# Moving the softmax's subtraction from GpSimd to VectorE and the running sum from VectorE to TensorE

## What was changed

`sub` moves from GpSimd to VectorE and works in place in `gated`; the buffers `e_sub` go. The running sum leaves VectorE: TensorE multiplies the z rows with an upper triangle of ones (`up_to`), where it transposed them, so that bank 7 holds the sums over the tokens of the group; `means` adds the sum of the groups before (`carry`) and divides in one instruction. The moments of z move from the end of VectorE's round to just behind the moments of v, and GpSimd's root for them likewise; `invert` moves ahead. On TensorE `weigh`, the softmax's sums, moves from behind the fourth logits to ahead of the third, and the first `turn_e` ahead of the fourth `add`.

```diff
         def _(eng):                              # gpsimd
+            eng.memset(up_to[:, :], 1.0).then_inc(s["rooted"], 1)
+            eng.wait_ge(s["rooted"], 1 + SEED)
+            eng.affine_select(out=up_to[:, 0:P], in_=up_to[:, 0:P], compare_op=ALU.is_ge, fill=0.0,
+                              base=0, pattern=[[1, P]], channel_multiplier=-1)
...
-            def sub(i, q, j):
-                eng.wait_ge(s["max_ready"], tile(i, q, j))
-                eng.wait_ge(s["eT_ready"], tile(i, q, j) - 2)
-                eng.tensor_tensor(e_sub[j % 2][:, :, :], gated[j][:, :, :],
-                                  over(running[j % 2][:, :, K - 1], 2, KP), ALU.subtract).then_inc(s["sub_ready"], 1)
...
                 if late:
                     scale_shift("v", g - 1)
+                if g + 2 in ALL:
+                    scale_shift("z", g + 2)
...
                 if late:
                     scale_shift("r", g - 1, 1)
                     number_rows(*row(g - 1), 1)
...
-                    sub(*row(g + 1), 0)             # and 1, 2, 3, between the scatters below
                 if old and late and g < NG:
-                    scatter(*row(g - 2), 1, range(4, 6))      # then 6, then 7
-                if g + 2 in ALL:
-                    scale_shift("z", g + 2)
+                    scatter(*row(g - 2), 1, range(4, 8))
...
             def means(chain, i, q):              # vector
                 p = q % 2
                 eng.wait_ge(s["zT_ready"], grp(i, q))
-                chain(eng.tensor_tensor_scan(cum[p][:, :], ones_f[:, :], bank[7][:, :],
-                                             0.0 if q == 0 else cum[1 - p][:, GN - 1:GN], ALU.mult, ALU.add))
+                past = 0.0 if q == 0 else carry[1 - p][:, 0:1]
+                if q + 1 < GPB:
+                    chain(eng.tensor_scalar(carry[p][:, :], bank[7][:, GN - 1:GN], past, None, ALU.add))
...
-                eng.tensor_tensor(ci[p][:, :], cum[p][:, :], inv_count[:, GN * q:GN * (q + 1)], ALU.mult)\
-                   .then_inc(s["ci_ready"], 1)
+                eng.scalar_tensor_tensor(ci[p][:, :], bank[7][:, :], past, inv_count[:, GN * q:GN * (q + 1)],
+                                         ALU.add, ALU.mult).then_inc(s["ci_ready"], 1)
...
+            def sub(i, q, j):
+                eng.wait_ge(s["max_ready"], tile(i, q, j))
+                eng.tensor_tensor(gated[j][:, :, :], gated[j][:, :, :],
+                                  over(running[j % 2][:, :, K - 1], 2, KP), ALU.subtract).then_inc(s["sub_ready"], 1)
...
                 if late:
                     v_moments(chain, *row(g - 1))
+                if ahead:
+                    eng.wait_ge(x_back[g + 2], 16)
+                    moments(chain, "z", at_x(g + 2), 1.0, LN_EPS)
                 if next_:
                     gate(*row(g + 1), 0)
...
                 if next_:
                     gate(*row(g + 1), 1)
                 if now:
+                    invert(*row(g))
+                if next_:
+                    sub(*row(g + 1), 0)
+                if now:
                     product(*row(g), 3)
                 if next_:
                     biggest(*row(g + 1), 1)
                     gate(*row(g + 1), 2)
+                    sub(*row(g + 1), 1)
                 if now:
                     product(*row(g), 4)
                 if next_:
                     biggest(*row(g + 1), 2)
                     gate(*row(g + 1), 3)
+                    sub(*row(g + 1), 2)
                 if now:
                     product(*row(g), 5)
                 if next_:
                     biggest(*row(g + 1), 3)
-                if now:
-                    invert(*row(g))
-                if ahead:
-                    eng.wait_ge(x_back[g + 2], 16)
-                    moments(chain, "z", at_x(g + 2), 1.0, LN_EPS)
+                if next_:
+                    sub(*row(g + 1), 3)
...
                 for j in range(GT):              # tensor, turn_z
-                    mm = eng.transpose(bank[7][:, P * j:P * (j + 1)], z[(i * GPB + q) % 3][:, j, :], ident[:, :])
+                    mm = eng.matmul(bank[7][:, P * j:GN], z[(i * GPB + q) % 3][:, j, :], up_to[:, 0:GN - P * j],
+                                    start=(j == 0), stop=(j == GT - 1))
...
                 if now:
                     add(*row(g), 1)
+                if now:
+                    weigh(*row(g))
                 if next_:
                     logit(*row(g + 1), 2)
...
                     logit(*row(g + 1), 3)
-                if now:
-                    weigh(*row(g))
+                if next_:
+                    turn_e(*row(g + 1), 0)
                 if now:
                     add(*row(g), 3)
-                if next_:
-                    turn_e(*row(g + 1), 0)
```

More of the change, by code:

```diff
@@ L81, in hybrid_block @@
         ones = sb("ones", [P, GN], bf16)
-        ones_f = sb("ones_f", [P, GN])
+        up_to = sb("up_to", [P, GN])
         same_head = sb("same_head", [P, H])
@@ L199, in hybrid_block @@
         z = [sb(f"z{n}", [P, GT, C]) for n in range(3)]
-        cum = two("cum", [P, GN])
+        carry = two("carry", [P, 1])
         ci = two("ci", [P, GN])
@@ L204, in hybrid_block @@
         running = two("running", [P, H, KP])
-        e_sub = conv_two("e_sub", [P, H, KP])
         eT = conv_two("eT", [P, 4, GN])
@@ L451, in _ @@
             seed(eng, "rstd_a", "rstd_r", "w_high", "w_split", "rstd_z",
-                 "x_biased", "ids_ready", "ids_copied", "sub_ready", "rstd_v", "x_shifted", "rooted")
+                 "x_biased", "ids_ready", "ids_copied", "rstd_v", "x_shifted", "rooted")
             eng.memset(ident[:, :], 0.0)
@@ L461, in _ @@
             eng.memset(ones[:, :], 1.0)
-            eng.memset(ones_f[:, :], 1.0)
+            eng.memset(up_to[:, :], 1.0).then_inc(s["rooted"], 1)
+            eng.wait_ge(s["rooted"], 1 + SEED)
+            eng.affine_select(out=up_to[:, 0:P], in_=up_to[:, 0:P], compare_op=ALU.is_ge, fill=0.0,
+                              base=0, pattern=[[1, P]], channel_multiplier=-1)
             eng.memset(minus_half[:, :], -0.5)
@@ L471, in _ @@
             eng.memset(unused[:, :, :], 0.0).then_inc(s["rooted"], 1)
-            eng.wait_ge(s["rooted"], 1 + SEED)
+            eng.wait_ge(s["rooted"], 2 + SEED)
             eng.iota(unused[:, :, ROW:ROW + 1], pattern=[[P, CT], [0, 1]], base=NT * P, channel_multiplier=1,
@@ L501, in scale_shift @@
                                   ALU.mult).then_inc(s[f"rstd_{norm}"], 1)
-            roots = [1]
+            roots = [2]
             def shift_x(i, q):
@@ L647, in _ @@
                     scatter(*row(g - 2), 1, range(6, 8))
-                if next_:
-                    sub(*row(g + 1), 0)
                 if old and late and g < NG:
-                    scatter(*row(g - 2), 1, range(4, 6))
[L652 to L661, removed]
-                if g + 2 in ALL:
-                    scale_shift("z", g + 2)
+                    scatter(*row(g - 2), 1, range(4, 8))
             settle(B - 1, 1)
@@ L859, in _ @@
                  "xbT_low", "hid_ready", "y_copied", "x_convolved", "var_z", "ci_ready", "gated_ready",
-                 "max_ready", "prod_ready", "inv_ready", "conv_ready", "var_v")
+                 "max_ready", "sub_ready", "prod_ready", "inv_ready", "conv_ready", "var_v")
             class Chain:
@@ L1172, in gate @@
                 eng.wait_ge(s["dyn_ready"], tile(i, q, j))
-                eng.wait_ge(s["sub_ready"], tile(i, q, j) - GT)
+                eng.wait_ge(s["eT_ready"], tile(i, q, j) - GT)
                 eng.scalar_tensor_tensor(gated[j][:, :, :], th[j % 2][:, :, :], 1.0,
@@ L1181, in biggest @@
                 eng.wait_ge(s["gated_ready"], tile(i, q, j))
-                eng.wait_ge(s["sub_ready"], tile(i, q, j) - 2)
                 eng.tensor_tensor_scan(running[j % 2][:, :, :].rearrange("p h k -> p (h k)"),
@@ L1504, in turn_e @@
                 eng.wait_ge(s["exp_ready"], tile(i, q, j) - 1)
-                rows = e_sub[j % 2][:, :, :].rearrange("p h k -> p (h k)")
+                rows = gated[j][:, :, :].rearrange("p h k -> p (h k)")
                 for g in range(4):
```

## The program it belongs to

```python
z = layernorm(x)
avg = cumsum(z, axis=1) / arange(1, l + 1)          # running mean over the tokens
ci = avg split into 16 heads of 8 channels
pc = ci @ W_pe + b_pe                                # 8 -> 2 x 31 per head
energy = stt + sigmoid(gate) * dyn                   # pc = (dyn, gate)
w = softmax(energy, axis=-1)                         # over 31 taps
out = sum over k of w[:, :, k] * padded_ci[:, k:k + l, :]
v = layernorm(out @ W_fc.T + z) * gamma + beta;  x = x + v
```

## Baseline

| what | value |
|---|---|
| median of 3 runs | 1015.4 us (1014.66 to 1021.26) |
| profiled execution, own time | 1013.07 us |
| its span | 1011.3 us |
| PE / PEld / DVE / ACT / POOL busy | 780.9 / 618.3 / 654.9 / 320.9 / 634.8 us |
| 590 to 626 us: PE / DVE / ACT / POOL busy | 31.07 / 34.71 / 8.90 / 27.01 us |
| `product`, line 1195 | x64, mean 2453 ns |
| `sub`, line 627, GpSimd | x32, mean 1306 ns |
| granted TensorE clock | 0.843 of full, mean of the span |

### Its profile

The page is one execution under the profiler, slowest core; times in us unless marked ns, Lnnn a source line. Parts: engine busy times, 40 slices in busy tenths (PEclk is TensorE's granted clock), DMA queues, the critical chain, the costliest instruction groups (busy, mean ns, idle before and its releaser), DMA issues. The chain is left out here.

```text
span 1011.3 us, 15729 instructions
## 1 busy us (share of the span) xinstructions
PE 780.9 (77%) x5256; PEld 618.3 (61%) x5264; DVE 654.9 (65%) x1544; ACT 320.9 (32%) x688; POOL 634.8 (63%) x508
## 2 busy tenths in 40 slices
PE   4767562499999993687887878768681599999993
PEld 3656451499999993332443434334241599999993
DVE  4777776457555542589999999999872245555541
ACT  1322110244444441313423324232221344444440
POOL 5236777168777775214566777677555468777874
PEclk9977555699999997779787977888765699999997
DMA  9993121245444434540422505144103244444434
GB/s 201 222 219 91 58 66 55 69 71 96 88 85 83 84 30 87 114 94 0 105 73 60 117 14 115 37 90 98 40 26 99 64 85 85 85 83 83 85 32 104
DMA packets 106242, 85.87 MB, mean 85 GB/s; under 512 B 12544, under 2 KB 89728, under 8 KB 106112
## 3 DMA queue, kind: packets, MB, share of 16 engines
q1 hardware_dynamic: 79040, 66.02, 27.7%
q0 software_dynamic: 27136, 19.02, 14.0%
HBM read 47.72 MB, written 39.39 MB: 86 GB/s over the span
## 5 line engine op out<-in xcount | busy, mean ns | idle before, releaser
L558 POOL DMA_INDIRECT resid<-yb,send_at x160 | 251.4, 1571 | 91.9 <-DVE yb L1073 48.5
L1393 PE MATMUL bank<-xbT_hi,w_lo 128*128 128x256 f32 x640 | 195.3, 305 | 5.1 <-DVE xbT_lo L1054 4.9
L1395 PE MATMUL bank<-xbT_hi,w_hi 128*128 128x256 f32 x640 | 181.8, 284 | 0.0
L1394 PE MATMUL bank<-xbT_lo,w_hi 128*128 128x256 f32 x640 | 181.7, 284 | 0.0
L1063 DVE TENSOR_TENSOR hid<-silu_g,bank 128x512 f32<-128x512 f32 x160 | 109.9, 687 | 93.4 <-PE bank L1395 66.8
L1195 DVE TENSOR_TENSOR arena_w<-taps,arena 128x2048 f32<-128x2048 f32 x64 | 156.8, 2453 | 10.1 <-PE bank L1535 4.9
L1418 PE MATMUL bank<-w_sb,hid 128*128 128x128 f32 x1280 | 155.6, 275 | 0.0
L729 ACT ACTIVATE silu_g<-bank 128x512 f32<-128x512 f32 x160 | 94.1, 588 | 177.1 <-PE bank L1395 177.0
L1418 PEld LDWEIGHTS bank<-w_sb,hid 128*128 128x128 f32 x1280 | 149.8, 192 | 0.0
L520 POOL DMA_INDIRECT slots<-xf,scatter_at x64 | 102.4, 1600 | 59.5 <-DVE scatter_at L1046 38.2
L1393 PEld LDWEIGHTS bank<-xbT_hi,w_lo 128*128 128x128 f32 x640 | 122.9, 192 | 7.3 <-DVE xbT_lo L1054 5.7
(11 more groups left out here) (172 smaller groups left out, 1237.7 us busy)
## 6 DMA issues: line engine op xcount, KB each, us to landing
taps<-ci_pad SPq DMA_DIRECT2D x56, 257.5 KB, 5.7
slots<-arena_w SPq DMA_DIRECT2D x16, 650.0 KB, 13.0
xb<-slots SPq DMA_DIRECT2D x16, 650.0 KB, 6.7
w_sb<-w12T SPq DMA_DIRECT2D x16, 512.0 KB, 3.9
w_sb<-w3T SPq DMA_DIRECT2D x16, 256.0 KB, 4.3
resid<-X SPq DMA_DIRECT2D x16, 256.0 KB, 2.3
resid<-yb,send_at POOLq DMA_INDIRECT x160, 3.3
taps<-ci_pad SPq DMA_DIRECT2D x8, 257.0 KB, 8.0
```

The lines of the kernel that those rows point to most:

```text
L558: eng.indirect_dma_start(resid[r], bass.IndirectOffsetOnAxis(send_at[b][:, t:t + 1], 0), yb[b][:, t, :], None, compute_op=ALU.add).then_in ...
L1393: eng.matmul(to, ws[1], xs[0], start=True, stop=False)
L1394: eng.matmul(to, ws[0], xs[1], start=False, stop=False)
L1395: return eng.matmul(to, ws[0], xs[0], start=False, stop=True)
```

## Expected

VectorE was taken to set the convolution's pace. Per group 2.6 - 1.1 - 1.5 - 1.3 = -1.3 us, -1.8 with a filled wait, about -14 us over seven and a half groups, kept as -12: 1003 us, range 990 to 1015.

## Timing with the edit

The kernel now needs 1.3% less time.

| | before | after |
|---|---|---|
| median | 1015.8 us (4 runs, 1014.66 to 1021.26) | 1003.41 us (4 runs, 997.97 to 1006.69) |
| ratio | | 0.9874, 95% interval 0.9841 to 0.9907 |
| profiled execution, own time / span | 1013.07 / 1011.3 us | 1005.55 / 1003.7 us |
| DVE / POOL busy | 654.9 / 634.8 us | 648.3 / 572.4 us |
| granted TensorE clock, mean | 0.843 | 0.855 |

The kernel is 1.3% faster. In the two profiled executions the convolution, from its first z moments (400.08 and 400.53 us) to the first row split of the second experts, fell from 395.0 to 385.0 us. Of these 10 us, 8.2 lie between the first and the last product.

The account below looks back on a forecast made before the run.

Parts of the forecast that it names:

- VectorE sets the pace: Convolution stage: VectorE, busy 34.71 of 36 us against TensorE's 31.07 and GpSimd's 27.01, bounds it; one group about every 43 us.
- The running sum frees 1.1 us of VectorE per group: VectorE, each group: the running sum over tokens, 1.27 us, gives way to a carry of an estimated 0.2 us.
- TensorE's longer products are mostly hidden: TensorE, each group: four transposes of 1.02 us become products of 2.5 us, +1.5 us, mostly hidden in nearly 5 us idle.
- The move of the subtraction nets about zero per group: VectorE, each group: four subtractions add 2.6 us; ending the collision with GpSimd saves 1.5 us (product) and 1.3 us (z moments).
- The sums ahead of the third logits delay those by under 4 us: TensorE: the earlier sums delay the third logits by under 4 us, ahead of a gate with about that much room.
- The rival: TensorE's longer chain delays VectorE at every gate, scatters keep products slow: about 1026 us; slower by over 1% given 0.10.

## Afterwards

### Why the number was right and the sum behind it was not

The prediction of 1003 us (990 to 1015) met 1003.41 us, a ratio of 0.9874 (0.9841 to 0.9907), and it met it by luck. The main cause of the gain, by the runs: the subtraction has left GpSimd, and the new orders on VectorE and TensorE came with it. Neither pays much without the other. With the subtraction moved alone the kernel took 1011.0 us (ratio 0.9968), with the new orders alone 1022.7 us (1.0067), with both but the running sum on VectorE 1004.6 us (0.9899).

Which of the orders pays depends on where the running sum is. With it on TensorE, as in the kernel after, the softmax's sums must not stand in front of the addition that frees a product's buffer: put back there, together with the first turned tile and the reciprocal of the sums, they took the kernel to 1015.8 us. With it on VectorE and the subtraction moved, the products waited only 2.0 us for additions even in the old order; what the new orders shortened there is VectorE's wait for the normalized v rows that ScalarE makes (12.6 to 7.2 us) and for the router's exponential (2.4 us to none), and no run takes them apart.

The running sum on TensorE, which the prediction credited with most of the gain, adds nothing that these runs can tell from zero: 1004.6 us without it, 1003.4 us with it, and the intervals overlap.

Step by step, as the prediction put it:

- VectorE sets the pace: half right. Leaving the subtraction out altogether shortened the products from 2453 to 2287 ns and the running scans too, but the kernel only reached 1010.1 us (0.9946). The products then waited 8.3 us for additions of TensorE. TensorE, busy 31.1 us of 36 where VectorE was busy 34.7 us, is the next limit, and close.
- The running sum frees 1.1 us of VectorE per group: right as busy time (10.0 us of scans became 1.1 us of carries), wrong as a gain. This is the first step that failed, with the one on TensorE's cost below: in the kernel after, VectorE waits 5.5 us ahead of the masks, the routing counts that come behind the longer products (nothing before), and 10.7 us for the running sums (4.9 us before). That is 11.3 us of new waits for 8.9 us saved.
- TensorE's longer products are mostly hidden: wrong. They took 3.74 us where the estimate was 2.5 us, at a granted clock of 0.62 of full on the mean; with the subtraction put back on GpSimd a group of them took 2.39 us at the full clock, so the estimate was right for that clock. Moved alone into the kernel before, the sum made it slower by 1.4% (1029.5 us).
- The move of the subtraction nets about zero per group (2.6 us gained, 1.5 and 1.3 us lost): right for the move alone (1011.0 us). In the kernel after, the subtractions measure 21.5 us (32 of 671 ns), and the products give back 11.0 us, where 11 us were reckoned for all groups. The z moments give back 5.4 us where 10 us were reckoned; 2.7 us of running scans were not in the sum. What the sum left out is the path: logits, gate, subtraction, turned tile, exponential. With the subtraction put back on GpSimd alone, TensorE waited 33.3 us for it and the kernel took 1025.7 us.
- The sums ahead of the third logits delay those by under 4 us, ahead of a gate that has that much room: right as far as it goes, since in the kernel after the gates waited 0.2 us for logits in the whole stage. But the prediction booked no gain for this, and that is the second step that failed. With the sums put back behind the fourth logits (and with them the first turned tile and the reciprocal), the kernel took 1015.8 us (0.999). Where they stood, TensorE had idled for a gate, its clock had fallen, and the sums, 3.7 us at the full clock and up to 6.8 us at the lower one, kept back the addition that frees a product's buffer. Moved ahead, they fill that idle time: TensorE's waits for gates went from 12.6 us to none.
- The rival, that TensorE's longer chain would make VectorE wait at every gate while scatters keep the products slow, 1026 us: near the times that single parts reach, and only half the mechanism. With the running sum moved alone VectorE did wait for TensorE, but for the additions (17.0 us) and hardly at the gates (2.8 us); what kept the products slow was the subtraction, not the scatters.

So some 8 of the 14 us reckoned came from a term, the scan, that is worth little, and the orders, given less than 4 us, were worth 6 us once the subtraction was on VectorE (1011.0 to 1004.6 us), the place of the sums, the first turned tile and the reciprocal 12 us once the running sum was on TensorE (1015.8 to 1003.4 us), and a loss without the move (1022.7 us). The errors cancelled; that is the luck.

### What to carry to other kernels

Where two engines are both near nine tenths busy, price a move by the chain it lies on and by what stands behind it in the other engine's order, not by busy time alone; here the same reordering cost 0.7% by itself and brought 0.7% after the move. Work that nobody waits for soon (here the sums) is well placed in the idle time of an engine that works in order, ahead of the wait, and badly between that wait and what frees a buffer (1003.4 against 1015.8 us). An operation that sits on a chain between other engines is badly placed on the engine whose order is full of slow issues: with the subtraction put back on GpSimd, one whose input was there at 626.42 us started at 631.64 us, behind two issues of scatters. The Trainium skill (Perfetto Trace Analysis, "Optimizing Scalar/DVE Operations") warns that moving work between VectorE and GpSimd might not help, since they share a read port, and this case adds that the way back to VectorE can pay, 22 us (1025.7 to 1003.4 us), for more than the port's sake: the products and running scans got 17.6 us shorter by it, less than the 21.5 us that the subtractions cost VectorE, and the rest came from waits that ended.

### What the runs showed of the hardware

- Twice the granted clock of TensorE was at the lower of its two levels (1.2 GHz) soon after an idle ahead of the fourth logits. Behind 2.49 us it was 0.50 of full from 573.7 to 576.0 us, where it had been 1.00 from 566 to 571 us; behind 3.67 us it was 0.50 from 530 to 536 us. Logits took 1.02 to 1.13 us before such an idle and up to 1.87 and 2.05 us after it.
- One kernel's time follows the granted clock from run to run: the changed kernel had spans of 996.2, 999.4, 1003.7 and 1004.8 us at mean clocks of 0.866, 0.861, 0.855 and 0.854.
- A product of 2.29 us took 3.82 us beside a GpSimd subtraction of 1.11 us: it lost 1.53 us, more than the subtraction's own length. It ended 2.15 us after the subtraction ended, and the 15 lengthened products of the kernel before all ended 2.14 to 2.17 us after one: by these rows a product runs its length once the subtraction is through, even one that by its record had started first.
